# Attention's softmax maxima taken half a group ahead, and projection's first chunk loaded inside attention

### What does this kernel compute?

```python
# B = 2, S = 2048, D = 512, H = 16, HD = 32
def attention(h, Wqkv, bqkv, Wproj, bproj):
    B, L, _ = h.shape
    qkv = (h @ Wqkv + bqkv).reshape(B, L, 3, H, HD)
    q, k, v = jnp.moveaxis(qkv, 2, 0)
    scale = HD ** (-0.5)
    attn = jnp.einsum('blhd,bmhd->bhlm', q, k) * scale
    attn = jax.nn.softmax(attn, axis=-1)
    out = jnp.einsum('bhlm,bmhd->blhd', attn, v).reshape(B, L, D)
    return out @ Wproj + bproj

tp = (jax.nn.silu(time_emb) @ Wt + bt)[:, None, :]
shift_msa, scale_msa, gate_msa, shift_mlp, scale_mlp, gate_mlp = jnp.split(tp, 6, axis=-1)
h = layernorm(x, g1, be1)
h = h * (1.0 + scale_msa) + shift_msa
h = attention(h, Wqkv, bqkv, Wproj, bproj)
x = x + gate_msa * h
h = layernorm(x, g2, be2)
h = h * (1.0 + scale_mlp) + shift_mlp
h = jax.nn.gelu(h @ W1 + b1, approximate=False) @ W2 + b2
x = x + gate_mlp * h
```

### What does the change do?

Maxima are now numbered by half groups (`n`, 0 to 31) and run half a group ahead, so 64 tiles, not 128, stand ahead of the first 24 tiles of the lead. The queries and keys have two buffers instead of three; the loads of a group are issued at other steps of the group before it. The first group's loads are split by head. The rows of a half group are sent by four transfers instead of two for a group. The space of the third buffer holds projection's weights, gates, bias and first chunk, which are loaded inside attention. In projection the loads of a chunk's attention output are released by the low parts of two chunks before, ahead of the wait for that chunk's residual sums.

```diff
-        NM = 2 * MT * 4
+        NM = MT * 4
-        U = 3
+        U = 2
-        LOADS = [3, 6, 9, 12, 15, 18]
+        LOADS = [1, 2, 3, 5, 6, 7]
...
         def m_tile(g, step, c):
-            ahead = 1 if step < ST - LEAD else 2
-            return (g + ahead, (step + LEAD) % ST * 4 + c) if g + ahead < NG else None
+            n, at = 2 * g + step // MT, step % MT
+            ahead = 1 if at < MT - LEAD else 2
+            return (n + ahead, (at + LEAD) % MT * 4 + c) if n + ahead < 2 * NG else None
...
+        def load_head(eng, h):
+            for i in range(6):
+                if i < 3:
+                    dst, src = qs[0][i * HD:(i + 1) * HD, h], q_v[(0, 0, 1)[i], 0, :, h, 0:S]
+                else:
+                    dst, src = ks[0][(i - 3) * HD:(i - 2) * HD, h], k_v[(0, 1, 0)[i - 3], 0, :, h, 0:S]
+                eng.dma_start(raw(dst), src).then_inc(head_loaded[h], 16)
...
-            def rows(g):
-                sp.wait_ge(m_read, turn(g) + 1)
-                for h in range(2):
-                    sp.dma_start(raw(qs[g % U][KD + h:KD + h + 1]).rearrange("a h (t n) -> a (h t) n", n=P),
-                                 raw(nm[:, h, :])).then_inc(top_rows[g % U], 16)
+            def rows(n):
+                g, half = divmod(n, 2)
+                sp.wait_ge(m_read, turn(n) + 1)
+                for w in range(2):
+                    for h in range(2):
+                        row = qs[g % U][KD + w:KD + w + 1, h, half * (S // 2):(half + 1) * (S // 2)]
+                        sp.dma_start(raw(row).rearrange("a (t n) -> a t n", n=P),
+                                     raw(nm[h * 8:(h + 1) * 8, w, :])).then_inc(top_rows[g % U], 16)
...
-            load(0)
+            load_head(sp, 0)
+            load_head(sp, 1)
+            load_v(0)
             load(1)
-            load_v(0)
             load_v(1)
-            load(2)
             rows(0)
+            for c in range(DC):
+                sp.dma_start(keep["p_stage"][:, c, :], io["Wproj"][c * P:(c + 1) * P, :]).then_inc(weights_early, 16)
...
+                if n == 2 * NG - 2:
+                    sp.wait_ge(o_stored, 64 * (2 * NG - 2))
+                    sp.wait_ge(z_kept, 32 * (2 * NG - 2))
+                    load_output(sp, io, 0, keep["p_of"], keep["p_zr"], first_o, first_z)
...
             def ahead(g, step):
-                if step == 1:
+                if g + 1 == NG:
+                    return
+                if step in LOADS:
+                    load_part(act, g + 1, LOADS.index(step))
+                if step == 8:
                     act.wait_ge(step_done, g * ST)
-                if step == 2 and g + 1 < NG:
                     load_values(act, g + 1)
-                if step in LOADS and g + 2 < NG:
-                    load_part(act, g + 2, LOADS.index(step))
...
+def load_output(sp, io, i, of, zr, o_loaded, z_loaded):
+    at = bass.ds(i * 512, 512)
+    sp.dma_start(of[:], io["o_d"][:, at].rearrange("(c p) n -> p c n", p=P)).then_inc(o_loaded, 16)
+    for c in range(DC):
+        sp.dma_start(zr[:, c, :], io["z_d"][c * HPC:(c + 1) * HPC, at].unsqueeze(1).to_broadcast([HPC, HD, 512])).then_inc(z_loaded, 16)
...
 # projection, SyncE
-            load(0, 0)
-            load(1, 1)
+            load_o(1, 1)
+            load_x(0, 0)
...
+            for i in range(NCH):
+                s = i % 2
+                if i + 2 < NCH:
+                    sp.wait_ge(o_lo, DC + i)
+                    load_o(i + 2, s)
                 sp.wait_ge(x2_ready, i * 4 + 4)
                 sp.dma_start(io["x2_d"][bass.ds(i * 512, 512), :].rearrange("(n p) d -> p n d", p=P), x2[s][:]).then_inc(x_stored[s], 16)
-                if before(i, NCH - 2):
-                    load(i + 2, s)
+                if i + 2 < NCH:
+                    load_x(i + 2, s)
```

More of the change, by code:

```diff
@@ L957, in attention_phase @@
         gathered = [m.sb(f"gathered{i}", [P, 4, 512]) for i in range(2)]
-        mx = m.sb("mx", [P, 32, 4])
-        top = m.sb("top", [P, 32])
-        nm = m.sb("nm", [32, 2, P], F32R)
+        mx = m.sb("mx", [P, MT, 4])
+        top = m.sb("top", [P, MT])
+        nm = m.sb("nm", [MT, 2, P], F32R)
         zs, oc = m.sb("zs", [P, 512]), m.sb("oc", [P, 512])
@@ L973, in attention_phase @@
         first_sent, sent = m.sems("first_sent", 2), m.sems("sent", 2)
+        head_loaded = m.sems("head_loaded", 2)
+        weights_early, first_o, first_z = m.sem("weights_early"), m.sem("first_o"), m.sem("first_z")
         block = m.block()
@@ L1001, in attention_phase @@
             for step in range(ST):
-                if step == ST - LEAD + 1 and g + 1 < NG:
-                    fill(f"turned {g + 1}")
+                n = 2 * g + step // MT + 1
+                if step % MT == MT - LEAD + 1 and n < 2 * NG:
+                    fill(f"turned {n}")
                 for c in range(4):
@@ L1022, in exps, with turn @@
             return turns_of[g, step, 3] + 1
-        def turn(g):
-            return place[f"turned {g}"]
+        def turn(n):
+            return place[f"turned {n}"]
         def bank(at):
@@ L1091, in keep_inverted @@
                     sp.dma_start(z_v[g // 2, h, g % 2, half], packed[h * 64:(h + 1) * 64, :]).then_inc(z_kept, 16)
-            load(0)
+            load_head(sp, 0)
+            load_head(sp, 1)
+            load_v(0)
             load(1)
-            load_v(0)
             load_v(1)
-            load(2)
             rows(0)
[L1099 to L1112, removed]
+            for c in range(DC):
+                sp.dma_start(keep["p_stage"][:, c, :], io["Wproj"][c * P:(c + 1) * P, :]).then_inc(weights_early, 16)
+            for b in range(B):
+                sp.dma_start(keep["p_gate"][b][:], io["gate_d"][0, b * (S // 512)]).then_inc(weights_early, 16)
+            sp.dma_start(keep["p_bp"][:], io["rows"][6:7, :].to_broadcast([P, D])).then_inc(weights_early, 16)
+            for n in range(2 * NG):
+                if n >= 1:
+                    store(n - 1)
+                send_first(n)
+                if n >= 1:
+                    pack(n - 1)
+                    keep_inverted(n - 1)
+                if n + 1 < 2 * NG:
+                    rows(n + 1)
+                if n == 2 * NG - 2:
+                    sp.wait_ge(o_stored, 64 * (2 * NG - 2))
+                    sp.wait_ge(z_kept, 32 * (2 * NG - 2))
+                    load_output(sp, io, 0, keep["p_of"], keep["p_zr"], first_o, first_z)
             store(2 * NG - 1)
@@ L1117, in _ @@
             sp.wait_ge(z_kept, 32 * 2 * NG)
+            sp.wait_ge(weights_early, 16 * (DC + B + 1))
+            sp.wait_ge(first_o, 16)
+            sp.wait_ge(first_z, 16 * DC)
         @block.gpsimd
@@ L1220, in _, with maxima, top_of, parts @@
         def _(dve):
[L1221 to L1224, removed]
+            def maxima(n, q):
+                if q == 0 and n >= 1:
+                    dve.wait_ge(top_ready, n)
+                at = place[n, q]
                 dve.wait_ge(m_done, at + 1)
                 nc.vector.tensor_reduce(mx[:, q // 4, q % 4:q % 4 + 1], bank(at)[:], AX.X, ALU.max).then_inc(m_read, 1)
-            def top_of(g):
-                dve.wait_ge(m_read, place[g, NM - 1] + 1)
+            def top_of(n):
+                dve.wait_ge(m_read, place[n, NM - 1] + 1)
                 nc.vector.tensor_reduce(top[:], mx[:], AX.X, ALU.max, negate=True).then_inc(top_ready, 1)
[L1232 to L1237, removed]
+            def parts(n):
+                turned = bank(turn(n))[0:MT, 0:P]
+                dve.wait_ge(m_done, turn(n) + 1)
+                if n >= 1:
+                    g, half = divmod(n - 1, 2)
+                    dve.wait_ge(top_rows[g % U], (g // U * 2 + half + 1) * 64)
                 nc.vector.tensor_copy(nm[:, 0, :], turned).then_inc(nm_hi, 1)
-                dve.wait_ge(nm_hi, g + 1)
+                dve.wait_ge(nm_hi, n + 1)
                 nc.vector.tensor_tensor(nm[:, 1, :], turned, nm[:, 0, :], ALU.subtract).then_inc(m_read, 1)
@@ L1260, in _ @@
                     n = 2 * g + step // MT - 1
[L1261 to L1264, removed]
+                    if step % MT == MT - LEAD and n + 2 < 2 * NG:
+                        top_of(n + 2)
+                    if step % MT == MT - LEAD + 1 and n + 2 < 2 * NG:
+                        parts(n + 2)
                     for c in range(4):
@@ L1273, in _, with maxima, top_of @@
         def _(pe):
[L1274 to L1278, removed]
+            def maxima(n, q):
+                at, (g, half) = place[n, q], divmod(n, 2)
+                k = g % U
+                if n == 0 and q % 32 == 0:
+                    pe.wait_ge(head_loaded[q // 32], 96)
+                if half == 0 and q == 0 and g >= 1:
+                    pe.wait_ge(loaded[k], (g + k) // U * 96)
                 wait_bank(pe, at)
-                h, t, mc = q // 64, q // 4 % MT, q % 4
```

(74 more changed lines are left out.)

### What did one profiled run look like?

How to read it: one execution, slowest core, us unless ns; L and a number is a source line. 1 busy time by engine, 2 the same in 40 slices (tenths; PEclk the granted TensorE clock), 3 DMA queues, 4 the chain that set the end, 5 groups by cost and what they waited for, 6 DMA issues and landing times. The chain is left out here.

```text
span 3570.6 us, 45393 instructions
## 1 busy us (share of the span) xinstructions
PE 3329.7 (93%) x17036; PEld 2237.9 (63%) x17036; DVE 2006.8 (56%) x3384; ACT 1537.6 (43%) x2790; POOL 1573.1 (44%) x590
## 2 busy tenths in 40 slices
PE   7989996998899999999999999999946699999999
PEld 6478885777455555555555555554324478888887
DVE  1278884443887877787777877775033332222222
ACT  0011113443056666666666666667613342222222
POOL 1033331000067887788777878778834200000000
PEclk9899997999599999999999999999967899999999
DMA  4222223444446776667766776666655431111100
GB/s 153 85 80 94 93 86 138 171 169 151 104 110 159 184 170 163 162 160 177 183 167 167 168 178 164 162 150 144 145 158 193 169 132 39 39 39 38 38 33 24
DMA packets 200487, 458.89 MB, mean 129 GB/s; under 512 B 61419, under 2 KB 83179, under 8 KB 169582
## 3 DMA queue, kind: packets, MB, share of 16 engines
q1 hardware_dynamic: 142126, 265.59, 22.3%
q0 software_dynamic: 18432, 134.23, 18.5%
q10 hardware_dynamic: 39744, 56.63, 6.1%
HBM read 165.71 MB, written 88.34 MB: 71 GB/s over the span
## 5 line engine op out<-in xcount | busy, mean ns | idle before, releaser
L1226 DVE TENSOR_REDUCE att_mx<-att_pM 128x1 f32<-128x512 f32 x2048 | 1249.4, 681 | 328.8 <-PE att_pM L1281 328.3
L1211 ACT ACTIVATE att_prob<-att_pS 128x512 f32<-128x512 f32 x2048 | 1040.3, 620 | 440.3 <-PE att_pS L1328 438.9
L1153 POOL TENSOR_TENSOR att_acc<-att_acc,att_prob 128x2048 f32<-128x2048 f32 x224 | 1029.8, 4597 | 204.5 <-ACT att_prob L1211 192.1
L1281 PE MATMUL att_pM<-att_ks,att_qs 96*128 96x512 f32 x2048 | 843.5, 426 | 21.3 <-DMA att_ks<-qk_d 21.2
L1328 PE MATMUL att_pS<-att_qs,att_ks 98*128 98x512 f32 x2048 | 844.3, 416 | 4.0 <-ACT att_prob L1211 3.7
L1328 PEld LDWEIGHTS att_pS<-att_qs,att_ks 98*128 98x128 f32 x2048 | 384.7, 189 | 350.1 <-issue 203.2
L1296 PE MATMUL att_pO<-att_prob,att_V 128*32 128x512 f32 x4096 | 497.4, 603 | 0.0
L1281 PEld LDWEIGHTS att_pM<-att_ks,att_qs 96*128 96x128 f32 x2048 | 404.7, 198 | 129.3 <-DVE att_mx L1226 52.4
L1782 DVE TENSOR_TENSOR mlp_us<-mlp_tu,mlp_us 128x512 fp32r<-128x512 f32 x128 | 89.7, 701 | 536.9 <-ACT mlp_us L1755 536.9
L1825 PE MATMUL mlp_pu<-mlp_hs,mlp_W 128*128 128x512 f32 x1536 | 371.1, 391 | 19.6 <-DVE mlp_W L1774 19.6
L1844 PE MATMUL mlp_pa<-mlp_W,mlp_us 128*128 128x512 f32 x1536 | 368.8, 389 | 0.0
(11 more groups left out here) (197 smaller groups left out, 3037.8 us busy)
## 6 DMA issues: line engine op xcount, KB each, us to landing
att_gathered<-att_prob POOLq DMA_DIRECT2D x128, 1024.0 KB, 7.9
att_gathered<-att_prob SPq DMA_DIRECT2D x64, 1024.0 KB, 4.7
qk_d<-qkv_qs SPq DMA_DIRECT2D x64, 512.0 KB, 2.7
att_qs<-qk_d ACTq DMA_DIRECT2D x39, 512.0 KB, 8.4
att_ks<-qk_d ACTq DMA_DIRECT2D x39, 512.0 KB, 7.5
gat_xT<-in_xT SPq DMA_DIRECT2D x32, 256.0 KB, 3.2
gat_xrow<-in_x SPq DMA_DIRECT2D x32, 256.0 KB, 2.8
x_d<-gat_x SPq DMA_DIRECT2D x32, 256.0 KB, 2.1
```

The costliest lines, as they stand in the source:

```text
L1153: nc.gpsimd.tensor_tensor(acc[half][:], old[:], new[:], ALU.add).then_inc(added, 1)
L1211: nc.scalar.activation(prob[step % PR][:, c, :], pS[at % 3][:], ACT.Exp, scale=SCALE).then_inc(exp_done, 1)
L1226: nc.vector.tensor_reduce(mx[:, q // 4, q % 4:q % 4 + 1], bank(at)[:], AX.X, ALU.max).then_inc(m_read, 1)
L1281: nc.tensor.matmul(bank(at)[:], qs[k][0:KD, h, t * P:(t + 1) * P], ks[k][0:KD, h, mc * 512:(mc + 1) * 512], start=True, stop=True).then_in ...
```

### How fast was the old version?

| | before |
|---|---|
| time, median of 3 | 3568.59 us |
| the profiled execution: its time, its span | 3572.36 us, 3570.6 us |
| TensorE matmuls busy | 3329.7 us (93%) |
| VectorE busy | 2006.8 us (56%) |
| ScalarE busy | 1537.6 us (43%) |
| GpSimd busy | 1573.1 us (44%) |
| mean granted TensorE clock | 0.949 of full speed |
| first maxima matmul of attention starts at | 903.16 us |
| first matmul of projection starts at | 2629.99 us |

### Did it help?

The edit hardly moved the run time (-0.37%).

The changed kernel took 3558.44 us (median of 20 runs, 3548.03 to 3571.98) against 3572.14 us before (median of 20 as well): a ratio of 0.9963, with a 95% interval of 0.9955 to 0.9972. It is 0.4% faster where 2.2% was forecast.

| stretch | before, us | after, us | difference | forecast |
|---|---|---|---|---|
| up to the first maxima | 903.2 | 896.1 | -7.1 | -7 |
| first maxima to first score | 91.0 | 52.7 | -38.3 | -38 |
| first score to attention's last matmul | 1602.1 | 1686.7 | +84.7 | +17 |
| from there to projection's first matmul | 33.8 | 11.1 | -22.6 | -21 |
| projection, first to last matmul | 213.4 | 183.3 | -30.1 | -30 |

What follows compares the result with a forecast made beforehand. Three stretches were said to matter: attention's start, the next group's loads and projection. 38 + 7 + 21 + 30 - 3 - 4 - 10 = 79 us off 3568.6 gives 3490 us, 8 times in 10 between 3455 and 3522.

Steps and rivals of the forecast that it cites:

- The start: Attention before its first score: 64 maxima tiles go, 38 us, and loading head 0 alone first saves 7 us of wait.
- The last group and the splits: Attention: maxima tiles reappearing in the last group give back 3 us; fifteen more transpositions and splits cost perhaps 4 us.
- The loads: Next group's loads, wanted at step 10, take 8.4 us to land against 8.7 us of steps; 10 us charged over groups.
- Projection: Projection's first matmul group waits about 21 us less; in its loop, 30 of 54 us of TensorE's waits go.
- The slow side: Two buffers: last load lands 16 us after issue, TensorE stands 7 us or more in 14 groups, 3595 us; slower 0.04.

### Why was the prediction wrong?

**The main cause.** The forecast was 3490 us and the time is 3558. The miss stands in attention's loop (first score to last matmul), which grew by 84.7 us where 17 were forecast. The change issues three loads of keys at steps 5 to 7 of a group, just when the finished sums of the half before release two gathers of 1 MB. The last of them is issued 8.0 us before TensorE wants it and lands 10.8 us after issue (10.3 is the median of all); the transfers of the packed sums land up to 17.5 us after theirs, and TensorE stands in each of 14 groups. With the same loads issued at steps 1 to 3, ahead of the gathers, and nothing else changed, the kernel took 3480.6 us, and the loop 71.0 us less. So 71.0 of the 84.7 us belong to where the loads are issued. Of the other 13.7, a kernel with half groups and three buffers, its loads spread as before, shows 4.2 as the price of half groups; the remaining 9.5 came with two buffers and were not taken apart.

**The start: right.** The prediction took 64 maxima tiles at 0.60 us off the front, 38 us, and 7 us off the first wait. The tiles measured 38.3 us. The first wait fell from 21.2 to 13.1 us, by 8.1, and the first maxima matmul came 7.1 us earlier; that this meets the 7 to a tenth is luck, as in nine kernels with the head-split start it came anywhere between 889 and 897 us.

**The last group and the splits: small, as said.** The maxima tiles that reappear in the last group were put at 3 us, the further transpositions and splits at 4 us of longer loop. With three buffers and spread loads the loop was 4.2 us longer than before; with two buffers and the loads ahead of the gathers 13.7 us, of which two buffers' part was not separated.

**The loads: the failed step.** The prediction saw that the last load had "nearly nothing to spare": 8.4 us to land, 8.7 us of steps until it is wanted. It charged 10 us for 14 groups; the real cost was 71, and this term is the step that failed. That late loads beside the gathers would hold TensorE up was right; three things were missed in its size.

- The landing time was carried over from another traffic. The 8.4 us were those of queries, with loads at steps 3, 6, 9 and so on (keys took 7.5). In the change the queries at steps 1 to 3 landed in 5.1 us and the keys at steps 5 to 7 in 10.3, where the DMA share was 0.95 from 1064 to 1081 us, after 0.55 from 1050 to 1064. That makes 2.8 us of waiting in this group, and 35.0 us in the 14. The cure was not a faster landing: with all six loads at steps 1 to 3 the keys still took 10.5 us, but the last two were issued 14.8 us earlier and so landed long before they were wanted. The Trainium skill, page "DMA: Bandwidth & Descriptors", section "Issuing engines are not separate DMA queues", states that transfers started by different engines run on the same DMA engines and interleave; the trace agrees, as the two gathers that SyncE issues took 10.1 us beside ScalarE's loads and 6.0 with the loads out of the way.
- More than one deadline lay in that stretch. The four small transfers of the packed sums go behind the gathers (13.6 us to landing in the same group, 3.6 with the loads issued earlier), and VectorE waits for them in order, ahead of the reduction that the transposition needs. With the keys cut by head so that none was waited for, the kernel still took 3567.8 us, and TensorE stood 32.9 us behind VectorE. With the reciprocal two steps later as well it took 3571.4 us and stood 36.3 us for the rows of maxima. Moving the deadlines back won nothing, moving the loads forward won the 71 us.
- A wait costs more than its length. TensorE waited 40.6 us for keys and for VectorE in the loop, and 2.1 us in all with the loads ahead of the gathers, so about 39 of the 71.0 us are idle time. In groups with a wait of 0.8 or 1.0 us the clock stayed at full speed and the group took 101.2 and 101.5 us, close to the 100.8 of the kernel without waits. In one with 2.8 us the granted clock fell to 0.51, about 1.2 GHz, for 7 us, and the group took 105.9 us; with 4.9 us, 108.4. In eleven of the 14 groups a window of 7 us at such a wait had a granted clock of 0.51 to 0.76, in three of 1.00. The rest of the 71.0, about 32 us, is put down to matmuls at the lower clock. That fits the clock of the whole loop, 0.98 against 1.00 with the loads ahead (0.02 of 1686.7 us is 34 us, an estimate from rounded shares). The Trainium skill, page "TensorE: Matmul & The Clock Gate", section "HAM oscillation — how this bites in real kernels", describes this pattern, a wait for a transfer after which the next work starts at the lower clock, each time anew; the trace agrees for eleven of the 14 groups, a matmul of 0.40 us taking 0.63 us behind such a wait. With 12 spare matmuls in each wait, at the same DMA share, the window that had 0.51 kept 1.00, so the fall goes with the idle time. But that kernel (3568.6 us), and the one that also had the late reciprocal (3560.3 us), met other waits instead, so that the fall costs 32 us rests on the traces and not on a time.

**Projection: right in sum, in part by luck.** The head, with weights and first chunk loaded early, was to give 21 us and gave 22.6; the loop, with its loads released earlier, was to give 30 of the 54 us that TensorE waits there for low parts and for ScalarE's evictions, and gave 30.1. Of these two waits it was that for the evictions that went (25.7 to 6.4 us), while the one for low parts hardly moved (28.3 to 25.5); together they gave 22.1 us. Another 6.8 us are busy time of TensorE (148.0 to 141.2 us, at a granted clock of 0.80 before and 0.85 after), which the prediction did not count.

**The slow side** of the prediction had the last load land 16 us after issue, TensorE stand 7 us or more in each of 14 groups, the early loads of projection gain nothing, and 3595 us (its own terms add up to 3599). TensorE did stand in each of 14 groups, but for 2.5 us in the mean, with keys landing in 10.3 us; and the early loads were worth 22.6 us, which kept the kernel faster than before. The chance of "faster" held, the range did not.

### What carries over to other kernels?

A landing time read from a profile holds for the traffic around it: before loads are moved, look at the DMA share window by window, and put them where it is low, ahead of the event that releases the large transfers. That need not make them land faster; it gives them time, and it frees the small transfers behind the large ones. A slack of some tenths of a microsecond that recurs in each group is to be priced as if it were missed, and the wait with what the clock loses behind it. When removing a wait wins nothing, look for the next late arrival: if each wait removed uncovers another transfer, suspect the traffic and not the deadline.

### What did the runs show that was not expected?

Waits of 2.8 us in a stream of matmuls otherwise without a gap were enough for a granted clock of half over a window of 7 us, and waits of 0.8 and 1.0 us were not. In between it went either way: a window behind a wait of 1.8 us had 0.55, and a pair of waits of 1.6 and 2.1 us in one group left the clock at 1.00. Cutting the loads into halves by head, two at a step and so with the same bytes, left the keys' landing at 9.9 us for 256 KB, about that of 512 KB. And the load of values, issued last, took 24.6 us to land in the changed kernel and 8.9 us with the other loads ahead of the gathers, at the same step.
